# Row maxima of a causal attention from two 64-row products at once, read two PSUM banks at a time

**Profiler page.** One profiled execution on the slowest core, in us unless ns is written; L12 is line 12 of the kernel. 1 busy time (PEld: TensorE's weight loads), 2 busy tenths in 40 slices (PEclk: granted clock), 3 DMA queues, 4 the chain that ended last, 5 costly groups with the idle time before them and its releaser, 6 DMA issues.

```text
span 1837.5 us, 28337 instructions
## 1 busy us (share of the span) xinstructions
PE 1524.8 (83%) x8089; PEld 659.6 (36%) x8090; DVE 1251.4 (68%) x2830; ACT 932.0 (51%) x1835; POOL 435.2 (24%) x293
## 2 busy tenths in 40 slices
PE   6766677759999999998319634999999999979999
PEld 2222222413333333332208511233333333256665
DVE  8699998668888888880701044888888888244444
ACT  3833232325777777776303221377777777841121
POOL 5489799110011000011060160011000111000000
PEclk8889788958999999998559855699999999969999
DMA  2112222132111111110611143111111111000001
GB/s 74 38 63 75 74 74 93 46 84 54 41 40 52 40 39 52 40 27 2 188 53 48 47 79 85 38 43 52 38 42 46 38 47 35 6 18 18 17 17 31
DMA packets 67540, 91.67 MB, mean 50 GB/s; under 512 B 14041, under 2 KB 50081, under 8 KB 67457
## 3 DMA queue, kind: packets, MB, share of 16 engines
q1 hardware_dynamic: 65426, 86.66, 16.6%
q0 software_dynamic: 2048, 4.20, 1.2%
HBM read 74.50 MB, written 16.32 MB: 49 GB/s over the span
## 4 chain that ended last, share of the span: by engine, by line
PE 68%; DVE 20%; ACT 6%; POOL 2%; issue 2%; DMA 2%; SPq 1%; DVEq 0%; POOLq 0%; ACTq 0%
PE psum_a L1071 17%; PE psum_a L1053 15%; PE psum_b L1041 12%; DVE arena L581 6%; DVE arena L548 4%; PE psum_a L1766 4%; PE psum_b L1766 3%; PE psum_b L1775 2%; ACT psum_a L472 2%; PE psum_a L1775 2%; POOL expert_inputs L1525 2%; DVE extra L1330 2%; PE psum_a L1056 2%; DVE extra L1327 1%; PE psum_b L1026 1%
## 5 line engine op out<-in xcount | busy, mean ns | idle before, releaser
L1211 ACT ACTIVATE arena<-psum_a 128x512 f32<-128x512 f32 (+3 forms) x1280 | 595.2, 537 | 207.2 <-PE psum_a L1053 102.1
L1330 DVE TENSOR_REDUCE extra<-psum_b 128x1 f32<-128x512 f32 x768 | 486.6, 683 | 71.8 <-PE psum_b L1041 70.0
L1041 PE MATMUL psum_b<-arena 72*128 72x512 bf16 (+3 forms) x1280 | 422.9, 368 | 33.5 <-DMA arena<-k_parts 31.8
L1053 PE MATMUL psum_a<-arena 75*128 75x512 bf16 (+3 forms) x1280 | 415.7, 353 | 3.7 <-ACT arena L1211 3.7
L1071 PE MATMUL psum_a<-arena,extra 128*32 128x512 f32 x2560 | 342.7, 607 | 1.8 <-ACT arena L1211 1.4
L1327 DVE CUSTOM_DVE_ANT_0 extra<-psum_b,mask_q 128x512 bf16<-128x512 f32 (+3 forms) x512 | 224.5, 486 | 73.8 <-PE psum_b L1041 61.0
L1053 PEld LDWEIGHTS psum_a<-arena 75*128 75x128 bf16 x1280 | 118.5, 98 | 350.9 <-ACT arena L1211 287.1
L286 POOL TENSOR_TENSOR arena<-arena,extra 128x1024 f32<-128x1024 f32 x48 | 170.7, 3570 | 42.0 <-DVE arena L581 29.8
L956 POOL TENSOR_TENSOR arena<-arena 128x512 f32<-128x512 f32 x64 | 81.7, 1277 | 414.9 <-ACT arena L1202 281.0
L1041 PEld LDWEIGHTS psum_b<-arena 72*128 72x128 bf16 x1280 | 118.9, 100 | 152.9 <-DMA arena<-k_parts 32.3
L1202 ACT ACTIVATE arena<-psum_a 128x512 f32<-128x512 f32 x128 | 76.4, 597 | 93.7 <-PE psum_a L1071 93.7
(11 more groups left out here) (306 smaller groups left out, 1688.1 us busy)
## 6 DMA issues: line engine op xcount, KB each, us to landing
arena<-q_parts SPq DMA_DIRECT2D x192, 96.0 KB
arena<-k_parts SPq DMA_DIRECT2D x192, 96.0 KB
extra<-c_rows SPq DMA_DIRECT2D x32, 512.0 KB, 3.6
arena<-in_L_ffn_fc_w_dram SPq DMA_DIRECT2D x32, 256.0 KB, 5.9
k_parts<-arena SPq DMA_DIRECT2D x40, 128.0 KB, 2.4
q_parts<-arena SPq DMA_DIRECT2D x24, 128.0 KB, 2.4
arena<-in_L_ffn_w_dram SPq DMA_DIRECT2D x24, 128.0 KB, 2.1
expert_inputs<-zeros SPq DMA_DIRECT2D x4, 512.0 KB, 6.0
```

The lines of the kernel that those rows point to most:

```text
L1041: m = e.matmul(ps[:, at:at + width], s.mq[0:ROWS, b, i * P:(i + 1) * P], s.mk[0:ROWS, b, c * CW:c * CW + width], start=True, stop=True)
L1053: m = e.matmul(score_bank(p)[:, at:at + width], s.ek[0:ROWS + 3, b, j * P:(j + 1) * P], s.eq[0:ROWS + 3, b, (c + 1) * CW - width:(c + 1) * ...
L1211: m = e.activation(probabilities(s, b, kind, quad, k, width), score_bank(p)[:, at:at + width], ACT.Exp)
L1330: m = e.tensor_reduce(s.mpart[:, i, c:c + 1], ps[:, at:at + length], AX.X, ALU.max)
```

**Timings so far.**

- time, median of 3: 1837.83 us (1835.11 to 1839.06)
- profiled execution: span: 1837.5 us
- TensorE busy: 1524.8 us (83%)
- VectorE busy: 1251.4 us (68%)
- ScalarE busy: 932.0 us (51%)
- GpSimd busy: 435.2 us (24%)
- `L1041` maximum products, both attentions: 422.9 us, 1280 of them
- `L1330` unmasked maximum reads: 486.6 us, 768 of them
- `L1327` masked maximum reads: 224.5 us, 512 of them

**Reference program.**

```python
# L0_ffn_ref (its attention); L1_attn_ref has the same attention without biases and layer norm
q = (x @ q_w + q_b) / math.sqrt(HEAD)
k = x @ k_w + k_b
v = x @ v_w + v_b
q, k, v = (split(q), split(k), split(v))
scores = jnp.einsum('bhqd,bhkd->bhqk', q, k)
scores = jnp.where(causal, scores, neg)
attn = jax.nn.softmax(scores, axis=-1)
ctx = jnp.einsum('bhqk,bhkd->bhqd', attn, v)
...
x = x + _L0_attn_ref(...)     # gated selective scan
x = x + _L0_ffn_ref(...)      # attention, then 16 experts
x = x + _L1_attn_ref(...)     # attention
x = x + _L1_ffn_ref(...)      # 8 experts and a shared one
```

**Patch.** Each maximum product now covers 64 rows, 8 of the 9 part products: the one of the third parts of q and k is left out. These 64 rows are stored twice, on partitions 0 to 63 and 64 to 127 of `mq` and `mk`, with twelve loads per head where there were six. A piece of the ring is two banks wide. The product into its first bank reads the lower 64 partitions, that into its second bank the upper 64. An unmasked piece holds two neighbouring query tiles against one key chunk, and VectorE reduces both in one instruction; a masked piece holds three or four diagonal tiles, each with a masked read of its own. The ring has two such pieces in the same four banks; a head has 17 pieces where it had 34.

```diff
--- before.py
+++ after.py
@@ -611,21 +611,23 @@
 
         def tail(i):
             return (i % 4 + 1) * P
-        def max_piece(*reads):
-            at, products, taken = 0, [], []
-            for i, c in reads:
-                width = CW if c < i // 4 else tail(i)
-                products.append((i, c, width, at))
-                taken.append((i, c, at, width, c == i // 4))
-                at += width
-            return products, taken
-        MAX_PIECES = [max_piece((1, 0), (5, 1)), max_piece((9, 2), (13, 3))]
+
+
+        def diagonal_pair(*places):
+            products = [(i, i // 4, tail(i), at) for i, at in places]
+            return products, [(i, 1, i // 4, at, tail(i), True) for i, at in places]
+
+        def full_pair(i, c):
+            return [(i, c, CW, 0), (i + 1, c, CW, CW)], [(i, 2, c, 0, 2 * CW, False)]
+        MAX_PIECES = [diagonal_pair((1, 0), (9, CW), (5, 2 * P), (13, CW + 2 * P))]
         for g in range(NC):
-            MAX_PIECES += [max_piece((4 * g, g), (4 * g + 2, g)), max_piece((4 * g + 3, g))]
-            MAX_PIECES += [max_piece((i, c)) for i in range(4 * g, 4 * g + 4) for c in range(g)]
-        NB = 4
+            MAX_PIECES.append(diagonal_pair((4 * g + 2, P), (4 * g + 3, CW), (4 * g, 0)))
+            MAX_PIECES += [full_pair(i, c) for c in range(g) for i in (4 * g, 4 * g + 2)]
+        NB = 2
         NMAX = len(MAX_PIECES)
-        AHEAD_MAX = 17
+        AHEAD_MAX = 8
+        MAX_ROWS = 8 * HD
+        MAX_LOADS = 12
         SUM_SLOT, TURN_SLOT = 8, 14
 
         def step_order(first=False, turns=False, maxima=True, early=True, scores=True):
@@ -634,14 +636,14 @@
             def vector_time(x):
 
                 if x[0] == "max":
-                    return sum(150 + read[3] for read in MAX_PIECES[x[1]][1]) + (900 if x[1] == NMAX - 1 else 0)
+                    return sum(150 + read[4] for read in MAX_PIECES[x[1]][1]) + (900 if x[1] == NMAX - 1 else 0)
                 return 200
             order = []
             queue = [("max", n, 1) for n in range(AHEAD_MAX, NMAX)] if maxima else []
             found = len(queue)
             queue += [("max", n, 2) for n in range(AHEAD_MAX)] if early else []
             if maxima:
-                queue.insert(min(found + 2, len(queue)), ("maxrow", 0, 1))
+                queue.insert(min(found + 1, len(queue)), ("maxrow", 0, 1))
             total = sum(vector_time(x) for x in queue)
             done = 0
             for t in range(NSC):
@@ -672,8 +674,8 @@
         LEN_RING = {kind: sum(len(ring) for ring in rings) for kind, rings in RINGS.items()}
         assert LEN_RING["mid"] % NB == 0
 
-        FIRST_RING = ([("max", n, 1) for n in range(NMAX)] + [("max", n, 2) for n in range(2)] + [("maxrow", 0, 1)]
-                      + [("max", n, 2) for n in range(2, AHEAD_MAX)])
+        FIRST_RING = ([("max", n, 1) for n in range(NMAX)] + [("max", 0, 2), ("maxrow", 0, 1)]
+                      + [("max", n, 2) for n in range(1, AHEAD_MAX)])
         AHEAD = NB
         START = AHEAD + len(FIRST_RING)
 
@@ -864,7 +866,7 @@
                 affine(NC - 1)
 
         def ring(n):
-            return psum_b[:, n % NB * CW:(n % NB + 1) * CW]
+            return psum_b[:, n % NB * 2 * CW:(n % NB + 1) * 2 * CW]
         context_bank = psum_a[:, 3 * CW:4 * CW]
 
         def score_bank(p):
@@ -901,30 +903,40 @@
                     e.dma_start(k[24 * r:24 * r + 24, b, :],
                                 s.k_dram[bass.ds(h, 1), r:r + 3, :, :].rearrange("a i d t -> (a i d) t")).then_inc(done, 16)
 
+            def load_max(h, b):
+                for r in range(2):
+                    for shift in range(3):
+                        parts, at = 3 - (shift == 2), 64 * r + 24 * shift
+                        e.dma_start(s.mq[at:at + parts * HD, b, :],
+                                    s.q_dram[bass.ds(h, 1), 0:parts, :, :].rearrange("a i d t -> (a i d) t")).then_inc(s.m_loaded[b], 16)
+                        e.dma_start(s.mk[at:at + parts * HD, b, :],
+                                    s.k_dram[bass.ds(h, 1), (1, 2, 0)[shift]:(1, 2, 0)[shift] + parts, :, :].rearrange("a i d t -> (a i d) t")
+                                    ).then_inc(s.m_loaded[b], 16)
+
             def maxrow(h, b):
                 e.wait_ge(s.maxrow_turned, h + 1)
                 e.dma_start(s.m_dram[b, :, :], s.mrow[:, b, :]).then_inc(s.maxrow_stored, 16)
                 e.wait_ge(s.maxrow_stored, 16 * (h + 1))
                 e.dma_start(s.eq[ROWS:ROWS + 3, b, :], s.m_dram[b, :, :].rearrange("(i t) p -> i (t p)", i=3)).then_inc(s.maxrow_loaded[b], 16)
 
-            def step(h, b, load_max=True):
+            def step(h, b, more=True):
 
                 e.wait_ge(s.context_done, NS_H * (h + 1))
                 load(s.eq, s.ek, h + 1, 1 - b, s.e_loaded[1 - b])
                 maxrow(h + 1, 1 - b)
-                if load_max:
-                    load(s.mq, s.mk, h + 3, 1 - b, s.m_loaded[1 - b])
-
-            load(s.mq, s.mk, 0, 0, s.m_loaded[0])
-            load(s.mq, s.mk, 1, 1, s.m_loaded[1])
+                if more:
+                    load_max(h + 3, 1 - b)
+
+            load_max(0, 0)
+            load_max(1, 1)
             load(s.eq, s.ek, 0, 0, s.e_loaded[0])
             maxrow(0, 0)
-            load(s.mq, s.mk, 2, 0, s.m_loaded[0])
+            load_max(2, 0)
             with e.Fori(0, NH // 2 - 2) as i:
                 step(2 * i, 0)
                 step(2 * i + 1, 1)
             for h in range(NH - 4, NH - 1):
-                step(h, h % 2, load_max=h + 3 < NH)
+                step(h, h % 2, more=h + 3 < NH)
 
 
         def att_pool(e, s):
@@ -1038,7 +1050,8 @@
                 ps, kind, k = ring(n), x[0], x[1]
                 if kind == "max":
                     for i, c, width, at in MAX_PIECES[k][0]:
-                        m = e.matmul(ps[:, at:at + width], s.mq[0:ROWS, b, i * P:(i + 1) * P], s.mk[0:ROWS, b, c * CW:c * CW + width],
+                        half = slice(at // CW * MAX_ROWS, (at // CW + 1) * MAX_ROWS)
+                        m = e.matmul(ps[:, at:at + width], s.mq[half, b, i * P:(i + 1) * P], s.mk[half, b, c * CW:c * CW + width],
                                      start=True, stop=True)
                 else:
                     e.wait_ge(s.maxrow_split, h + 1)
@@ -1101,7 +1114,7 @@
                         context(h, b, k)
                     else:
                         if what == "max" and ahead == 2 and k == 0:
-                            e.wait_ge(s.m_loaded[b], 96 * (pair + 2))
+                            e.wait_ge(s.m_loaded[b], 16 * MAX_LOADS * (pair + 2))
                         ring_wait(first_piece(kind, pair, b) + idx)
                         if what == "sum":
                             sum_pair(pair - 1, phase(kind, b) + idx)
@@ -1111,10 +1124,10 @@
                             ring_piece(h + ahead, (b + ahead) % 2, phase(kind, b) + idx, (what, k))
                         idx += 1
 
-            e.wait_ge(s.m_loaded[0], 96)
+            e.wait_ge(s.m_loaded[0], 16 * MAX_LOADS)
             for n, (kind, k, ahead) in enumerate(FIRST_RING):
                 if (kind, k, ahead) == ("max", 0, 2):
-                    e.wait_ge(s.m_loaded[1], 96)
+                    e.wait_ge(s.m_loaded[1], 16 * MAX_LOADS)
                 ring_wait(AHEAD + n)
                 ring_piece(ahead - 1, ahead - 1, AHEAD + n, (kind, k))
             e.wait_ge(s.e_loaded[0], 96)
@@ -1319,15 +1332,15 @@
                 h, ps = 2 * pair + b + x[2], ring(n)
                 e.wait_ge(s.ring_filled, number + 1)
                 if x[0] == "max":
-                    if MAX_PIECES[x[1]][1][0][4]:
+                    if MAX_PIECES[x[1]][1][0][5]:
                         e.sem_inc(s.masking, 1)
-                    for i, c, at, length, masked in MAX_PIECES[x[1]][1]:
+                    for i, tiles, c, at, length, masked in MAX_PIECES[x[1]][1]:
                         if masked:
                             e.wait_ge(consts_ready, CONSTS)
                             m = e.tensor_tensor_reduce(s.unread[:, n % NB, at:at + length], ps[:, at:at + length], mask_q[:, 2 * CW - length:], 1.0, NEG,
                                                        ALU.add, ALU.max, s.mpart[:, i, c:c + 1])
                         else:
-                            m = e.tensor_reduce(s.mpart[:, i, c:c + 1], ps[:, at:at + length], AX.X, ALU.max)
+                            m = e.tensor_reduce(s.mpart[:, i:i + tiles, c], ps[:, at:at + length].rearrange("p (t n) -> p t n", t=tiles), AX.X, ALU.max)
                     m.then_inc(s.ring_freed, 1)
                     if x[1] == NMAX - 1:
```

**Outcome.** The kernel needs nearly the same time, 0.38% more.

The changed kernel takes 1843.96 us (median of 4 runs, 1842.0 to 1846.77) against 1837.62 us (4 runs): a ratio of 1.0038, 95% interval 1.0024 to 1.0052. It is slower by about 6 us, 0.4%, where 67 us less had been forecast.

What follows compares the result with a forecast made beforehand. The new limit was taken to be how TensorE and VectorE interlock: 23.6 us plus 1.6 us makes 25.2 us a head, a gain of 2.1 us over 32 heads, 67 us. Forecast: 1771 us, between 1738 and 1818.

Steps and rivals of the forecast that it cites:

- the saving on TensorE: In each head's maximum products, two 64-row products run at once, saving 3.7 us: TensorE needs 23.6 us a head.
- The interlock: At the ring of two pieces, TensorE and VectorE hold each other up: 1.6 us a head, making 25.2 us.
- The reads: On VectorE, a double read saves about 0.08 us and twelve save 1 us a head, leaving 22.2 us.
- First pass and loads: At each attention's start, about 2 us of reads saved, six more load issues costing about as much.
- The rival: In both attentions, halves do not overlap: TensorE keeps 27.3 us a head, waits add 0.7: 1860 us; chance of slower 0.10.

**Why the prediction was wrong.**

The forecast was 1771 us, 67 us less; the change made the kernel 6 us slower.

**The step that failed: the saving on TensorE.** The forecast said that two products of 64 rows at once need the time of one, so that 3.7 of the 7.5 us that a head's maximum products take would go and TensorE would need 23.6 us a head in place of 27.3; what it costs TensorE to change between forms of the array had no term in the sum, and so stood at nothing without a reason. The overlap is real: both products of a pair start within 4 ns and last as long as one, and the products of a head fell from 25.6 to 21.8 us. But TensorE doesn't pass from products of the whole array to products of its row halves for nothing. Each such change, called a passage here, costs 0.10 us in the trace, in both directions, and the order puts score and context products between nearly all maximum pieces: 53 passages a head in place of 21, 5.2 us in place of 2.0. A pair with a passage on either side takes 0.42 us, two products of 72 rows took 0.44. That is the main cause: 3.2 of the 3.8 us a head went back into passages, about 100 us over 32 heads. It was shown by itself: with only the rows of the products cut from 72 to 64 in the kernel before, nothing run side by side, the passages rose to 75 a head, 7.4 us, and the kernel took 2006.6 us, while two such products in a row stood 0.23 us apart, where two of 72 rows stand 0.22 apart.

The Trainium skill says as much in TensorEngine Tiling (Array Packing), section Tiling Modes: a change of the tiling mode, not just of the tile, drains TensorE. The trace agrees that it is the change of mode that costs, with 0.10 us each. Whether all of it is a drain, or part of it the load of the next weights, stays open. The loads, of 0.09 to 0.10 us each, do change their place: between products of one form they start up to 0.22 us ahead of their product, at each of 578 passages in 300 us of the kernel with 64 rows at most 0.005 us ahead of it.

The trace before already had the number: from a score product to a context product, which uses four column groups, 0.31 us passed where 0.22 pass between score products, and there were 21 such passages a head, in and out. I had read from the context products that parts of the array run side by side, and not what it costs to get there and back. Had I taken the same 0.10 us for row halves, which that trace doesn't show, the sum would have been 32 more passages, 3.2 us a head, and with the waits of the ring a forecast of no gain.

**The interlock.** The forecast gave 1.6 us a head for waits at a ring of two pieces. With the products into the second bank of each piece left out and the others of 72 rows, so with the work on TensorE that was forecast and no added passage, the waits were 1.7 us a head, 0.4 of them for score banks, and the kernel took 1777 us. Mechanism and size were right. In the changed kernel, where TensorE had 27.0 us of products and passages a head, the waits were 0.7 us, still 0.65 more than before: about 20 us over 32 heads, the second largest term. With products of 72 rows on the whole array back in the changed kernel they were 0.85 us, and the time 1865 us: the coarser ring is a loss by itself when TensorE sets the pace.

**The reads.** A read of 1024 elements follows another after 1.13 us at the closest, two of 512 take 1.20: 0.07 us saved, as forecast. VectorE did become less busy, 247.55 us in place of 255.10 of 300. It bought nothing, since TensorE still set the pace.

**First pass and loads.** Forecast as equal and opposite, 2 us each per attention. The first pass gained 0.9 us, and the twelve loads took 4.0 us more than the six, 8 us in all. With the 3.4 us by which the score stretches grew that makes 9.6 us; stages that the change doesn't touch gave some of it back. So the loads make an even result a slightly slower one.

**The rival.** The forecast had named 1860 us for the case that the halves do not overlap, with 0.7 us a head of waits. They do overlap, and the time was 1844. The kernel with two-bank pieces and 72 rows, which is the case that it described, took 1865 us with 0.85 us a head of waits. That the changed kernel shows 0.7 us of waits as well confirms nothing, since there the halves did overlap.

**What to carry to other kernels.**

Before a product is put on a part of the array, count how often the order of the work changes between forms, and take the price of one change from starts in the trace; here a pair of 512 columns saved 0.21 us and two changes took 0.20. Halves or column groups pay where many products of the same form follow each other. Saving changes by bunching work needs buffers deep enough for the bunch, also those of the work that is moved aside: 16 fewer changes a head saved 1.6 us and cost 2.0 us in waits, nearly all of them for the three score banks and not for the ring.

**What the runs showed of the hardware.**

- A passage between products of the whole array (72, 75 or 128 rows), of 64 rows, and of 32 columns costs 0.09 to 0.11 us at the clock of 1.00, for each pair of forms and in both directions. Between 72, 75 and 128 rows with 128 columns it is under 0.015 us.
- Two products of 512 columns on the two row halves, into different banks, run together at no loss: starts 4 ns apart, each 0.39 us long, as one alone.
- A product of 64 rows takes the array as long as one of 72: the next of its form follows 0.23 and 0.22 us after one of 512 columns.
- Over a passage the next weights are not loaded ahead: in 300 us of the kernel with 64 rows the load started at most 0.005 us ahead of its product at all 578 passages into products of 128 columns.
- The busy share of TensorE hides all this. A product's record spans 0.38 us and the next one starts after 0.22, so the extra 0.10 us lies inside the busy time: the kernel with 64 rows is busy for all 300 us from 500 to 800 us and has 1664 products in them, where the kernel before, as busy, has 1988: a sixth less work.
